# Layer two of a two-layer graph network on one core: plain one-hots and number row in PSUM bank 3, node-tile sums beside the third tile's weights

**Profile.** How to read it: one execution, slowest core, us unless ns; L and a number is a source line. 1 busy time by engine, 2 the same in 40 slices (tenths; PEclk the granted TensorE clock), 3 DMA queues, 4 the chain that set the end, 5 groups by cost and what they waited for, 6 DMA issues and landing times.

```text
span 3885.3 us, 121831 instructions
## 1 busy us (share of the span) xinstructions
PE 3593.0 (92%) x41545; PEld 3180.9 (82%) x41545; DVE 2433.5 (63%) x6163; ACT 509.8 (13%) x1191; POOL 2912.2 (75%) x3079
## 2 busy tenths in 40 slices
PE   7888889899999999999799999999999999999998
PEld 6888778888888888888687777777788888888887
DVE  6656556556666666666465566655566666666665
ACT  2000000001111111111111111111122221222122
POOL 7777777777777777777677777777777777777776
PEclk9999999999999999999899999999999999999999
DMA  6555555555555555555333333333333333333333
GB/s 169 141 136 141 136 140 140 140 137 150 151 149 152 147 149 148 153 147 149 86 78 78 79 78 78 79 78 78 79 84 87 85 85 87 85 85 85 86 85 75
DMA packets 508924, 436.28 MB, mean 112 GB/s; under 512 B 163464, under 2 KB 459378, under 8 KB 508626
## 3 DMA queue, kind: packets, MB, share of 16 engines
q0 software_dynamic: 147360, 251.69, 26.6%
q10 hardware_dynamic: 185546, 112.77, 10.6%
q1 hardware_dynamic: 175935, 70.68, 7.7%
HBM read 410.72 MB, written 24.06 MB: 112 GB/s over the span
## 4 chain that ended last, share of the span: by engine, by line
POOL 40%; issue 25%; PE 22%; DMA 7%; SPq 2%; DVE 2%; ACTq 1%; DVEq 1%; POOLq 1%; ACT 1%
POOL work L268 40%; PE psum_all L1075 10%; PE psum_all L323 5%; PE psum_all L327 4%; DMA work<-in_x,idx 3%; PE psum_all L457 2%; DMA work<-y_dram,idx 1%; DMA work<-in_src 1%; SPq L760 1%; DMA idx<-in_src 1%; DVEq L192 1%; DMA work<-in_x 1%; DVE work L282 0%; PE psum_all L476 0%; ACT work L416 0%
## 5 line engine op out<-in xcount | busy, mean ns | idle before, releaser
L268 POOL DMA_INDIRECT work<-y_dram,idx x1563 | 1482.7, 949 | 495.1 <-issue 445.0
L268 POOL DMA_INDIRECT work<-in_x,idx x1507 | 1428.5, 948 | 459.5 <-issue 431.6
L323 PE MATMUL psum_all<-work 128*128 128x128 f32 x6252 | 939.8, 287 | 224.0 <-DVE work L313 98.1
L323 PEld LDWEIGHTS psum_all<-work 128*128 128x128 f32 x6252 | 807.4, 194 | 380.0 <-DVE work L313 167.5
L1075 PE MATMUL psum_all<-work 128*128 128x160 f32 x5488 | 872.6, 309 | 0.2
L1075 PEld LDWEIGHTS psum_all<-work 128*128 128x128 f32 x5488 | 774.3, 192 | 19.7 <-issue 2.9
L309 DVE TENSOR_TENSOR work<-psum_all,work 128x384 f32<-128x384 f32 x521 | 290.7, 558 | 639.0 <-DMA work<-y_dram,idx 635.2
L1148 PE MATMUL psum_all<-fc,work 100*128 100x192 f32 x3126 | 650.5, 345 | 0.0
L1148 PEld LDWEIGHTS psum_all<-fc,work 100*128 100x128 f32 x3126 | 496.2, 190 | 90.9 <-issue 90.9
L1301 DVE TENSOR_TENSOR work<-work,psum_all 128x768 f32<-128x768 f32 (+1 forms) x476 | 437.5, 919 | 164.5 <-PE psum_all L1075 152.3
L1008 ACT ACTIVATE work<-psum_all 100x384 f32<-100x384 f32 x521 | 255.1, 490 | 1322.3 <-PE psum_all L1125 1302.4
(11 more groups left out here) (107 smaller groups left out, 1365.9 us busy)
## 6 DMA issues: line engine op xcount, KB each, us to landing
work<-in_x ACTq DMA_DIRECT2D x448, 240.0 KB
work<-y_dram,idx POOLq DMA_INDIRECT x1563
work<-in_x,idx POOLq DMA_INDIRECT x1507
rad_dram<-work SPq DMA_DIRECT2D x261, 45.0 KB
work<-rad_dram SPq DMA_DIRECT2D x521, 22.5 KB
work<-rad_dram SPq DMA_DIRECT2D x521, 15.0 KB
work<-rad_dram SPq DMA_DIRECT2D x521, 7.5 KB
work<-in_radial SPq DMA_DIRECT2D x87, 90.0 KB
```

The costliest lines, as they stand in the source:

```text
L268: pool.indirect_dma_start(gat[q][:, k, :], None, table, bass.IndirectOffsetOnAxis(idx[h][:, t:t + 1], 0)).then_inc(landed[q], 16)
L323: pe.matmul(bank[0].rearrange("p (j n) -> p j n", j=4), rows[:, k, 0:P], hots[:, k, 1:5, :], start=(k == 0), stop=(k == K - 1))
```

**Starting point.**

| what | value |
|---|---|
| median of 3 runs | 3899.14 us (3889.41 to 3901.19) |
| profiled execution's own time | 3887.15 us |
| span in the profile | 3885.3 us |
| granted TensorE clock, mean | 0.98 |
| TensorE matmul busy | 3593.0 us (92%) |
| GpSimd busy | 2912.2 us (75%) |
| VectorE busy | 2433.5 us (63%) |
| ScalarE busy | 509.8 us (13%) |
| chain that ended last: GpSimd | 40% |
| the same: issue | 25% |
| the same: TensorE matmul | 22% |

**Computes.**

```python
def _L1_gnn_ref(node_input, node_attr, edge_src, edge_dst, edge_attr, edge_length_embedded, ...):
    ...
    h = jax.nn.relu(edge_length_embedded @ W_fc1 * (1.0 / np.sqrt(N_BASIS))) * RELU_GAIN
    w = h @ W_fc2 * (1.0 / np.sqrt(N_RADIAL))
    w0, w1, w2, w3 = (w[:, :64], w[:, 64:128], w[:, 128:160], w[:, 160:192])
    ...
    y0 = l0[edge_src]
    y1 = l1[edge_src]
    e0 = edge_attr[:, :1]
    e1 = edge_attr[:, 1:4]
    m0 = w0 * y0 * e0
    m1 = (w1 * y0)[:, :, None] * e1[:, None, :]
    m2 = (w2 * e0)[:, :, None] * y1
    m3 = w3 * jnp.einsum('eud,ed->eu', y1, e1) * INV_SQRT3
    s0 = jax.ops.segment_sum(m0, edge_dst, num_segments=N) * inv
    ...
    out0 = si0 + 0.5 * o0
    out1 = si1 + 0.5 * o1
    return jnp.concatenate([out0, out1.reshape(N, 3 * MUL1)], axis=1)

x = _layernorm(x + _L0_gnn_ref(x, edge_attr_4, ..., edge_index), axis=-1)
x = _layernorm(x + _L1_gnn_ref(x, node_vec1, src, dst, edge_attr_4, edge_attr_10, ...), axis=-1)
```

**Modification.** In layer two the plain one-hots and the row of numbers 0 to 31 that they are compared with move to PSUM bank 3: one buffer for the plain ones in place of two, with a wait on the scaled ones of the block before. The node tile's sums in TensorE go from bank 3 to the last 160 columns of bank 5 or 7, beside the third edge tile's weights, and are issued ahead of block 3's weights. VectorE reads them (first_sum) in block 3 ahead of the products, and the statistics and ScalarE's root come a block earlier too.

```diff
--- before.py
+++ after.py
@@ -164,6 +164,10 @@
         rad_rest = banks[7][0:RP, 512 - RN:512]
         assert 2 * K * W + W + 1 + RN <= 512
 
+        plain1 = banks[3][:, 0:K * W].rearrange("p (k n) -> p k n", k=K)
+        iota1 = banks[3][:, K * W:K * W + W]
+        rows_beside = [banks[5 + 2 * s][:, 512 - D:512] for s in range(2)]
+
         w_of = [psum_all[:, 4 + 2 * s:6 + 2 * s, :].rearrange("p b (h d) -> p (b h) d", h=2)[:, 0:K, :] for s in range(2)]
 
         rad_dram = dram("rad_dram", [BLOCKS, 3, NB, BE], BF16)
@@ -447,14 +451,14 @@
                                scale=node_attr[:, bass.ds(t, 1)]).then_inc(self.y_copied, 1)
 
 
-            def sums(self, pe, t, last=None):
+            def sums(self, pe, t, last=None, rows=None):
 
                 pe.wait_ge(self.staged, t + 1)
                 if last in (None, 0) and not early(t, 1):
                     pe.wait_ge(self.half, t)
                 w, parts = ((msg_w, 5), (sum_w, 3))[self.layer]
                 for n in range(parts):
-                    mm = pe.matmul(self.sum_rows(last), self.buffers(last).stage[:, n, :], w[:, n, :], start=(n == 0), stop=(n == parts - 1))
+                    mm = pe.matmul(self.sum_rows(last) if rows is None else rows, self.buffers(last).stage[:, n, :], w[:, n, :], start=(n == 0), stop=(n == parts - 1))
                 mm.then_inc(self.summed, 1)
 
             def transposes(self, pe, t, last=None):
@@ -478,7 +482,11 @@
 
 
             def residual(self, dve, t, last=None):
-                b, rows = self.buffers(last), self.sum_rows(last)
+                self.first_sum(dve, t, last)
+                self.statistics(dve, t, last)
+
+            def first_sum(self, dve, t, last=None, rows=None):
+                b, rows = self.buffers(last), self.sum_rows(last) if rows is None else rows
                 dve.wait_ge(self.summed, t + 1)
                 if last is None:
                     dve.wait_ge(self.x_loaded, t * 16 + 16)
@@ -490,13 +498,16 @@
 
                     dve.scalar_tensor_tensor(out=b.res, in0=rows, scalar=0.0, in1=b.x, op0=ALU.max, op1=ALU.add)\
                        .then_inc(self.half, 1)
-                    dve.wait_ge(self.half, t + 1)
-                    dve.tensor_tensor(b.res, b.res, b.x, ALU.add).then_inc(self.res_done, 1)
-                    dve.wait_ge(self.res_done, t + 1)
                 else:
                     dve.scalar_tensor_tensor(out=b.res, in0=rows, scalar=node_attr[:, bass.ds(t, 1)], in1=b.x,
                                              op0=ALU.mult, op1=ALU.add).then_inc(self.half, 1)
-                    dve.wait_ge(self.half, t + 1)
+
+            def statistics(self, dve, t, last=None):
+                b = self.buffers(last)
+                dve.wait_ge(self.half, t + 1)
+                if self.layer == 0:
+                    dve.tensor_tensor(b.res, b.res, b.x, ALU.add).then_inc(self.res_done, 1)
+                    dve.wait_ge(self.res_done, t + 1)
                 dve.bn_stats(b.stats, b.res).then_inc(self.stats_done, 1)
 
             def variance(self, dve, t, last=None):
@@ -692,7 +703,7 @@
         idx_loaded = [[sem(f"idx{h}_loaded{n}") for h in range(2)] for n in range(2)]
         gathered = [[sem(f"gathered{n}_{s}") for s in range(U)] for n in range(2)]
         onehot_built, summed, added = ([sem(f"{m}{n}") for n in range(2)] for m in ("onehot_built", "summed", "added"))
-        operands_ready = sem("operands_ready")
+        operands_ready, scaled_built = sem("operands_ready"), sem("scaled_built")
         rad_loaded = [sem(f"rad_loaded{s}") for s in range(U)]
         hid_lin_done, hid_done, w_done, z_ready = (sem(n) for n in ("hid_lin_done", "hid_done", "w_done", "z_ready"))
 
@@ -1016,7 +1027,7 @@
                             relu(c + 1, 1 - s)
                         if tile is not None and q == 1:
                             nodes1.stage_sums(act, tile, added=(added[1], i * U))
-                        if tile is not None and q == 4:
+                        if tile is not None and q == 3:
                             nodes1.root(act, tile)
                 def ending():
                     for n, t in enumerate(LAST):
@@ -1144,13 +1155,13 @@
                         pe.wait_ge(hid_done, c + 1)
                         if not early(c, 2):
                             pe.wait_ge(z_ready, c - 1)
+                        if tile is not None and q == 3:
+                            nodes1.sums(pe, tile, rows=rows_beside[s])
                         for k in range(K):
                             mm = pe.matmul(w_of[s][:, k, 0:NW], hid[s][:, k * P:k * P + P], fc2[:], start=True, stop=True)
                         mm.then_inc(w_done, 1)
                         if not early(c, 1):
                             sums(c - 1, 1 - s)
-                        if tile is not None and q == 3:
-                            nodes1.sums(pe, tile)
                 def ending():
                     sums(USED - 1, (USED - 1) % 2)
                     staggered(pe, nodes1.sums)
@@ -1312,6 +1323,8 @@
                         nodes0.on_vector(dve, t)
                     ending()
 
+                dve.wait_ge(nodes0.trn_copied, NT)
+                dve.tensor_copy(iota1, iota[:]).then_inc(iotas_set, 1)
 
                 def body(i, first, last, tile, pick):
                     for q in blocks(last):
@@ -1320,21 +1333,27 @@
                         if not early(c, 2):
 
                             dve.wait_ge(summed[1], c - 1)
-                        onehots(dve, hot[s][:, :, 0, :], iota[:], t).then_inc(onehot_built[1], 1)
-                        scaled_onehots(dve, hot[s], hot[s][:, :, 0, :], t, onehot_built[1], c)
+                        if early(c, 1):
+                            dve.wait_ge(iotas_set, 3)
+                        else:
+                            dve.wait_ge(scaled_built, c)
+                        onehots(dve, plain1, iota1, t).then_inc(onehot_built[1], 1)
+                        scaled_onehots(dve, hot[s], plain1, t, onehot_built[1], c).then_inc(scaled_built, 1)
                         if q == 0:
 
                             bases = load_bases(0, U - 1) if first else load_bases(i * U - 1, U)
                         dve.wait_ge(gathered[1][q], i * (16 * K) + 16 * K)
                         dve.wait_ge(w_done, c + 1)
+                        if tile is not None and q == 3:
+                            nodes1.first_sum(dve, tile, rows=rows_beside[s])
                         weighted_rows(dve, prod[s], w_of[s], gat[q]).then_inc(z_ready, 1)
                         if early(c, 2) and q == 1:
                             dve.wait_ge(nodes0.cleared, NT)
                         if not early(c, 1):
                             add_sums(dve, c, banks[1 - s], bases[q - first], summed[1], added[1])
                         if tile is not None:
-                            if q == 4:
-                                nodes1.residual(dve, tile)
+                            if q == 3:
+                                nodes1.statistics(dve, tile)
                                 nodes1.variance(dve, tile)
                             if q == blocks(last)[-1]:
                                 nodes1.normed(dve, tile)
```

**Estimate beforehand.** GpSimd's issue of the gathers was taken to bound the kernel, with VectorE and TensorE following. The sum was 3899 us minus 0 to 2 us from less disturbance of GpSimd, predicted as 3897 us, range 3888 to 3904.

**Outcome.** Run time stayed within half a per cent, down by 0.21%.

The changed kernel takes 3890.35 us, median of 12 runs (3889.01 to 3893.79); the kernel before, timed beside it, 3899.72 us, median of 12. The ratio is 0.9979, 95% interval 0.997 to 0.9988: a small gain of 5 to 12 us, clear of noise and under 0.3%. In a second set the ratio was 0.9983 (0.9974 to 0.9992).

The account below looks back on a forecast made before the run.

Parts of the forecast that it names:

- GpSimd's gathers set the time of layer two: Layer two: GpSimd issues 1563 gathers without a stall, 1562 steps of 1.251 us making 1954 of 1957 us; none removed.
- under 2 us: Gain expected in layer two from disturbing GpSimd less, out of 4.1 us above the typical gather; layer one has 2.9 us.
- The rival, the first step of the node tile ahead of the products: Residual's first step, 0.4 us in 47 iterations, delays TensorE and gathers: 19 us, 3918 us; slower by over 0.3%: chance 0.05.
- The pause between the layers and the tail: 19.4 us waiting for stored rows between layers and 18.6 us behind the last gather's start; both were to stay.

**Why the prediction of no change over 0.3% held, and where its sum was too small.**

The prediction was 3897 us (3888 to 3904), "the same" within 0.3%. The measured time is 3890.35 us, by the ratio 0.21% under the kernel before. The forecast held by its width: its own sum allowed a gain of 0 to 2 us, and the measured gain is about 8 us (5 to 12). A gain at the upper end of that interval is 0.3%. Point by point:

- **GpSimd's gathers set the time of layer two, and the change removes none.** Right. Layer two is 1563 gathers of about 0.95 us with 0.30 us between them, and VectorE waits about 1.2 us for them in each block, before and after. That is why a change to VectorE's operands and to TensorE's order is worth so little.

- **The main cause of the gain: VectorE instructions with two operands in SBUF no longer hold gathers up.** Before, the plain one-hots (number row and destinations) and the scaled ones (plain one-hots and edge attributes) read both inputs from SBUF. The profile before has 49 gathers of layer two over 0.975 us, up to 1.324 us, and at 0.1 us after the start of every one of them one of these two instructions was running (34 times the scaled, 15 times the plain). With one input of each in PSUM there is not one such gather in two profiles of the changed kernel, nor in one of it with a further product added, though these instructions cover the same point of a gather 179, 175 and 451 times there. Layer one of the profile before says the same: there the plain one-hots and the number row lie in PSUM already, the same two instructions covered that point 319 times, and lengthened none. With the plain one-hots alone put back into SBUF the kernel took 3897.65 us beside 3898.57 for the kernel before and 3891.77 for the changed one, and 65 long gathers were back. Shifting the one-hots by one short product made the long gathers 160 and cost 11.0 us with the operands in SBUF, and made none long with them in PSUM.

- **The Trainium skill, SBUF — State Buffer, section "SBUF: two separate sides",** states this as a lock: VectorE and GpSimd share a port pair, a VectorE instruction with two SBUF inputs takes it against a GpSimd one that reads SBUF, and the one that starts first has it for its whole instruction while the other is blocked. The trace agrees on who takes part: the gather reads its indices from SBUF, and in layer two only instructions with two SBUF inputs lengthened one. It agrees also that a VectorE instruction well ahead makes the gather wait for its end. It differs on how long GpSimd holds. In the profile before, 30 scaled one-hots began between 0.045 us ahead of a gather and 0.03 us behind it. They gave way to the gather, but the longest took 632 ns against a median of 559, where a gather lasts 946 ns; 53 that began 0.03 to 0.3 us behind a gather's start took 560 ns at most. The measurement decides.

- **The step that was mis-sized: "under 2 us" from less disturbance of GpSimd.** The long gathers' time above 0.947 us was 5.0 and 6.5 us in two profiles of the kernel before; by the two ratios the gain was 6.6 and 8.2 us. The interval of each ratio takes in 5.0 and 6.5, so the long gathers can be all of it, and what lies above them is not shown to be more than spread. Two errors made the term small. It started from 4.1 us, which is the difference of a sum and 1563 typical gathers, and gathers a little shorter than the median hid part of the excess; counted one by one the long ones had 5.0 us. And layer one, which has its plain one-hots in PSUM and still 2.9 us by the same sum, was taken as the floor. Its long gathers come from other instructions: at 0.1 us after the start of all 26 of them (40 to 1888 us) one was running that reads both inputs from SBUF, such as the residual of the radial split (L293, 11 times) and the diagonal of the picked rows (L1289, 7 times). The split's steps of the same size with one input in PSUM (L291, L296) covered that point 50 times and lengthened none. In layer two nothing else held a gather up in the profile before, and both profiles of the changed kernel have no long gather left, so the floor there was 0.

- **The rival, the first step of the node tile ahead of the products, 19 us slower.** Nothing of it. With these sums moved alone the kernel measured 1.0004 (0.9995 to 1.0013). VectorE's wait for gathered rows fell from 605.5 to 579.3 us and took the step up, which is 18.4 us in 48 iterations. The same spare time swallowed a further product in every block in the changed kernel: 3883.06 us, ratio 0.9985.

- **The pause between the layers and the tail.** They stay, within what they vary by: the pause was 19.4 and 20.5 us in two profiles of the kernel before and 16.7 and 19.5 in two of the changed one; from the last gather's start to the end it was 18.6 and 18.8 us before, 17.6 and 20.2 after.

**What to carry to other kernels.**

Where gathers issued by GpSimd set the time, look at their longest durations as well as the median, and at which VectorE instruction is already running at their start: one with both inputs in SBUF can hold them, and one input in PSUM is enough to end that. The cost depends on how the two engines' instructions meet in time, so a small shift elsewhere can make it grow (5 us became 18 here). When the gain sought is a few microseconds in four thousand, one execution of each kernel does not show it: count the events in the trace, and compare the layer that was left alone.

**What the runs showed of the hardware.**

Executions of the same kernel come in two paces of GpSimd. The typical gather is 946 ns in one and 949 ns in the other, in both layers, and the step from gather to gather 1.250 or 1.253 us; over 3070 gathers that is about 9 us, as much as the change itself. The kernel before measured 3899.72, 3889.82 and 3898.57 us in three sets. What sets the pace stays open.

A gather is held up when a VectorE instruction with two inputs in SBUF began more than about 0.04 us ahead of it and still runs some 0.13 us after its start. In the profile before, one of the two one-hot instructions began at least 0.046 us ahead of a gather of layer two and ran at least 0.16 us past its start 42 times: all 42 gathers were over 0.975 us, and the other seven long ones lie at the edges of this condition. With the plain one-hots alone back in SBUF the scaled ones did so at 63 gathers, and all 63 were long. VectorE instructions with at most one input in SBUF met the same condition at 283 gathers before and at 289 after the change, and lengthened none.

The gather then waits for the end of the other instruction: it is lengthened by what is left of that less about 0.13 us. In the profile before, a gather that began at 2999.11 us met scaled one-hots that ran from 2999.06 to 2999.62 us, and took 1.32 us:

```profile
2999.06 0.56 DVE L282 TENSOR_TENSOR work<-work,sh 128x384 f32<-128x384 f32 x1
2999.11 1.32 POOL L268 DMA_INDIRECT work<-y_dram,idx  x1 [0.30 <-issue]
```

That is 0.51 us to the end of the one-hots and 0.37 us over the typical 0.95 us.

When the scaled one-hots began nearer to the gather's start, from 0.045 us ahead to 0.03 us behind, it was VectorE that waited, and only briefly. Of the 30 such cases in the profile before, no gather took over 0.951 us, and each of the one-hots ended 0.587 to 0.591 us after the gather's start. The longest of them took 0.63 us in place of 0.56:

```profile
3788.81 0.63 DVE L282 TENSOR_TENSOR work<-work,sh 128x384 f32<-128x384 f32 x1
3788.85 0.94 POOL L268 DMA_INDIRECT work<-y_dram,idx  x1 [0.30 <-issue]
```

In the profile of the changed kernel 11 scaled one-hots began in the same stretch and took 0.558 or 0.559 us. So 0.01 us in where VectorE's instruction begins decides which engine waits, and a gather waits far longer than VectorE does. Why the border lies there stays open.
